# A bias added by one more product, expert variants in another order of code, and a residual one quarter later

## The chip, the cores and the metric

One core of one Trainium2 chip. The metric is the device time of one execution in microseconds; the kernel is timed in several runs, and one further execution is profiled.

## What is computed

A gated cross-attention block with a mixture of experts behind it, over x of 8 x 512 tokens with 512 channels and a context of 8 x 512 x 384, all float32:

```python
x = x + tanh(g_xattn) * (attention(layernorm(x), ctx) @ Wo + bo)     # 16 heads of 32, softmax over 512 keys
logits = layernorm(x) @ router_w.T; probs = softmax(logits)          # 8 experts, each token goes to the best one
h = gelu(buf[e] @ w1[e] + b1[e]); eo = h @ w2[e] + b2[e]             # buf[e]: up to 768 tokens of expert e; 512 -> 2048 -> 512
x = x + tanh(g_ffn) * eo[chosen, place] * chosen_p                   # tokens beyond 768 get nothing
```

Products are made of exact parts: a float32 operand is split into a high part that TensorE takes exactly and the rest ("low"), and a product is low x high + high x low + high x high.

## The kernel before

There are two blocks of code, one after the other; in each of them every engine has a program written out by hand, in steps, and waits on semaphores.

**Attention.** Heads go in groups of four, 32 groups of 16 tiles; step s of the list does score tile s, the turned score of s - 22, and the weighing of s - 27. Into these steps "fills" are placed (PLAN, ENDING and `later`): projections, transposes, and from step BASE + 47 on the output projections "y", four row tiles in each of eight batches, 16 steps a batch. A y fill is three parts (steps), each of four products of 128x512 into a PSUM bank: low x high, high x low, high x high. After the last score (step 512) only y and what follows it is left, "the tail": for each batch DVE blends the attention's rows (`blend`, L791), ACT and DVE split them (`split_high` L664, `split_low` L796), PE makes y, DVE adds gate * y to the residual (L739), takes statistics, and normalises for the router, and SP stores the rows. In DVE's program the blends and splits of batch b + 1 stand among the y's of batch b.

The bias: the fill "bias" makes bv @ Wo in PSUM, DVE adds bo and multiplies by the gate (L731, L734), and POOL adds the result to each tile of the residual, after the residual's load (`add_bias`, L427, steps 46 to 49 of a batch). DVE's y waits for that addition (`biased`). POOL's other work in these steps is the clipping of the probabilities (L422) and a reciprocal root (L64, L66).

**Experts.** The eight experts come one after the other. An expert's tokens are gathered into six row tiles of 128, in the order TILE_PLACE, so that an expert with n filled tiles uses the first n of (0, 1, 3, 4, 2, 5). The hidden width is cut into four quarters c. PE's order is up 0, up 1, down 0, up 2, down 1, up 3, down 2, down 3 (`products`, L1157 and L1174). An up quarter is 8 groups of 12 products, each with half of the tokens; a down quarter is 12 products of 128x512 a tile, accumulated over the quarters in one PSUM bank for each tile. Among the down products of quarter 2 the next expert's rows are transposed (`turn`, L1140).

Behind each pair of up groups ACT takes the gelu (L1280), DVE splits it (`hh` L1379, `hl` L1388) and splits a piece of the coming weights (L1314, L1319). The gelu has two buffers, so ACT waits for `hl` of two groups before, and PE for ACT. At the end of the first quarter DVE makes the residual (`residual`, L1345 to L1359): g * b2 + row for six tiles, with the choice of the indices for the next gather and for the scatter. POOL's gather for the next expert (L1088, six indirect DMAs) waits for the residual (`res_done`), since it writes over the same rows; DVE normalises the gathered rows after the third quarter (L1325). At the end `finish` (L1361) adds the down result to the residual, tile by tile, and POOL scatters the tile (L1094).

PE's program has four variants of an expert, for 3, 4, 5 and 6 used tiles, chosen by two nested tests on the number that the router has counted (`expert`, L1197): the code of each variant is some 550 to 700 products long. The order of the code is: first test, second test, four tiles, three tiles, third test, five tiles, six tiles.

Of the kernel before, what the change touches and what calls it, by code (L numbers as in the profile page):

```python
# [80 lines left out]
def attention(nc, keep, early, Wo, x, ctx_in, Wq, bq, Wk, bk, Wv, attn_dram, rows_dram):  # L81
# [83 lines left out]
    with ExitStack() as ctx:  # L165
# [50 lines left out]
        ptmp = sb("ptmp", [P, T])  # L216
        prs = sb("prs", [P, T])
        padrow = sb("padrow", [1, W])
        att_free = sb("att_free", [P, CT, S])
        laid = lambda name, over: nc.alloc_sbuf_tensor_at(name, [P, CT, S], F32, offset=offset[over])  # L220
        res = [laid(f"res{i}", over) for i, over in enumerate(("wk", "cT", "qs0", "ks1"))]
# [56 lines left out]
        att_high = sem("att_high")  # L278
        att_low = sem("att_low")
        res_in = [sem(f"res_in{i}") for i in range(4)]  # L280
        biased = sem("biased")
        stored = [sem(f"stored{i}") for i in range(4)]
        pstats_done = sem("pstats_done")
        paggr_done = sem("paggr_done")
# [129 lines left out]
        @block.gpsimd  # L414
        def _(pool):
            def deviation(b):
                pool.wait_ge(aggr_done, (b + 1) * T)
                pool_rsqrt(pool, keep, rsqrt_done, b * 2, mv[:, :, 1], r0[:])

            def clip(n):  # L420
                pool.wait_ge(exp_done, (n + 1) * HG)
                pool.tensor_scalar(prob[n % QUADS][:], prob[n % QUADS][:], 1.0, EXP_FLOOR, ALU.min, ALU.max).then_inc(clipped, 1)  # L422

            def add_bias(b, t):
                pool.wait_ge(res_in[b % 4], 16 * (b // 4 + 1))
                pool.wait_ge(bias_set, 1)
                pool.tensor_tensor(res[b % 4][:, t, :], res[b % 4][:, t, :], bo_b[:], ALU.add).then_inc(biased, 1)  # L427

            def row_deviation(b):
                pool.wait_ge(paggr_done, (b + 1) * T)  # L430
                pool.wait_ge(pnewton, 4 * b)
                pool_rsqrt(pool, keep, prsqrt_done, 2 * b, pmv[:, :, 1], pr0[:])

            pool.memset(padrow[:], 0.0).then_inc(pad_made, 1)
            pool.memset(rwT[:], 0.0).then_inc(rwT_cleared, 1)
            pool.wait_ge(pad_made, 1)
            pool.wait_ge(rwT_cleared, 1)
            pool.dma_start(rows_dram[N:N + 1, :], padrow[:]).then_inc(pad_out, 16)
            for i in range(SLOTS):
                pool.memset(f32(ks[i][R3:R3 + 1, :, :]), -1.0).then_inc(minus_made, 1)  # L440
            pool.wait_ge(minus_made, SLOTS)
            pool.wait_ge(keep["made"], MADE)
            deviation(0)
            for s in range(LAST):
                if s % BT == 16 and s // BT + 1 < B:
                    deviation(s // BT + 1)
                u = s - TURN
                if 0 <= u < TILES and u % HG == HG - 1:
                    clip(u // HG)
                for b in range(B):  # L450
                    if 0 <= s - BASE - 16 * b - 46 < T:
                        add_bias(b, s - BASE - 16 * b - 46)
                    if s == BASE + 16 * b + 65:
                        row_deviation(b)
            pool.wait_ge(pad_out, 16)

        @block.tensor
        def _(pe):
            def fill(i, part, parts):
# [59 lines left out]
                elif kind == "nan":  # L519
                    pe.wait_ge(nan_s, 1)  # L520
                    last = pe.matmul(bank[:, 0:1], ones[:], nan_row[:], start=True, stop=True)
                elif kind == "y":
                    if n == 0 and part == 0:
                        pe.wait_ge(wo_low, CT)
                        pe.wait_ge(att_low, CT * (b + 1))
                    a, w = ((low_part, woh), (high_part, wol), (high_part, woh))[part]
                    for g in range(CT):
                        last = pe.matmul(bank[:], a[b % 2][:, g, n * P:(n + 1) * P], w[:, g, :],
                                         start=(part == 0 and g == 0), stop=(part == 2 and g == CT - 1))
                elif kind == "t":  # L530
                    pe.wait_ge(pxn_done, T * (b + 1))
                    for t in range(T):
                        last = pe.transpose(bank[:, t * P:(t + 1) * P], pxn[b % 2][:, t, n * P:(n + 1) * P], ident[:])
                elif kind == "logits":
                    pe.wait_ge(fill_high, highs(place["t", CT - 1, b]))
                    for c in range(CT):
                        last = pe.matmul(bank[c * STRIP:(c + 1) * STRIP, :], rwT[:, c, :], pxT[:, c, :], start=True, stop=True)
                else:
                    pe.wait_ge(pick_made, 1)
                    pe.wait_ge(fill_high, highs(place["logits", 0, b]))  # L540
                    for t in range(T):
                        last = pe.matmul(bank[:, t * E:(t + 1) * E], lT[:, t * P:(t + 1) * P], pick[:, 0:E], start=True, stop=True)
# [154 lines left out]
        def _(dve):  # L697
# [20 lines left out]
            def low(i):  # L718
# [10 lines left out]
                if kind == "bias":  # L729
                    dve.wait_ge(fill_full, i + 1)  # L730
                    dve.tensor_tensor(bo_b[:], bank[:], bo_b[:], ALU.add).then_inc(fill_low, 1)  # L731
                    dve.wait_ge(fill_low, lows(i))
                    dve.wait_ge(gate_done, 1)
                    dve.tensor_scalar(bo_b[:], bo_b[:], gate[:, 0:1], None, ALU.mult).then_inc(bias_set, 1)  # L734
                    return
                if kind == "y":
                    dve.wait_ge(biased, T * b + n + 1)
                    dve.wait_ge(fill_full, i + 1)
                    dve.scalar_tensor_tensor(out=res[b % 4][:, n, :], in0=bank[:], scalar=gate[:, 0:1], in1=res[b % 4][:, n, :],  # L739
                                             op0=ALU.mult, op1=ALU.add).then_inc(fill_low, 1)  # L740
# [155 lines left out]


TILE_PLACE = (0, 1, 3, 4, 2, 5)


def experts(nc, keep, w1, b1, w2, b2, rows_dram, out, CAP):
# [13 lines left out]
    with ExitStack() as ctx:  # L915
# [158 lines left out]
        def _(pool):  # L1074
# [14 lines left out]
                                            bounds_check=N, oob_is_err=False).then_inc(rows_in[k], 16)  # L1089

            def scatter(e):
                for k in range(ST):
                    wait_apart(pool, keep, out_done, e * ST, k + 1)
                    pool.indirect_dma_start(out, bass.IndirectOffsetOnAxis(ap=idx_s[:, k:k + 1], axis=0), res[:, k, :], None,  # L1094
                                            bounds_check=N - 1, oob_is_err=False).then_inc(scattered, 16)

# [26 lines left out]
        def _(pe):  # L1123
# [19 lines left out]
            def up(e, c, banks):  # L1143
                s = c % 2
                wait(pe, w1l_done, e * CH * CT, (c + 1) * CT)
                for n in range(UP):
# [11 lines left out]
                                             start=(i == 0 and k == 0), stop=(i == 2 and k == CT - 1))  # L1158
                    last.then_inc(up_full, 1)

            def down(e, c, banks, more=False):


# [1 line left out]
                wait(pe, hl_done, e * CH * FT, (c + 1) * FT)  # L1165
                wait(pe, w2l_done, e * CH * FT, (c + 1) * FT)
                for k in banks:
                    if c == 0:

                        wait(pe, out_done, e * ST, k + 1 - ST)  # L1170
                    parts = ((hl[s], w2h[s]), (hh[s], w2l[s]), (hh[s], w2h[s]))
                    for i, (h, w) in enumerate(parts):
                        for f in range(FT):
                            last = pe.matmul(y_bank[k][:], h[:, f, k * P:(k + 1) * P], w[:, f, :],  # L1174
                                             start=(c == 0 and i == 0 and f == 0), stop=(c == CH - 1 and i == 2 and f == FT - 1))
                    if c == CH - 1:

                        last.then_inc(y_full, min([n for n in banks if n > k], default=ST) - k)
                    elif k == banks[-1]:
                        last.then_inc(down_done, 1)  # L1180
                    if more and c == CH - 2:
# [2 lines left out]
                            turn(e + 1, n)  # L1184

            def products(e, more, used):
                banks = sorted(TILE_PLACE[:used])
                up(e, 0, banks)
                up(e, 1, banks)
                down(e, 0, banks)  # L1190
# [6 lines left out]
            def expert(e, more):  # L1197

                used = filled[e]
                with pe.If(used < ST - 1):  # L1200
                    with pe.If(used > ST - 3):
                        products(e, more, ST - 2)
                    with pe.Else():
                        products(e, more, ST - 3)
                with pe.Else():
                    with pe.If(used < ST):
                        products(e, more, ST - 1)
                    with pe.Else():
                        products(e, more, ST)


            pe.wait_ge(b1_in, 16)
# [95 lines left out]
        def _(dve):  # L1308
# [50 lines left out]
                                             op0=ALU.mult, op1=ALU.add).then_inc(res_done, 1)  # L1359

            def finish(e):  # L1361
                for k in range(ST):
                    wait(dve, y_full, e * ST, k + 1)
                    wait(dve, res_done, e * ST, k + 1)
                    dve.scalar_tensor_tensor(out=res[:, k, :], in0=y_bank[k][:], scalar=gp[:, k:k + 1], in1=res[:, k, :],  # L1365
                                             op0=ALU.mult, op1=ALU.add).then_inc(out_done, 1)

            def expert(e, more):
                for c in range(CH):
                    s = c % 2  # L1370
                    for f in range(FT):
# [14 lines left out]
                            w1_low(*nxt, 2 * f + 1)  # L1386
                        wait(dve, hh_done, e * CH * FT, c * FT + f + 1)
                        dve.tensor_tensor(hl[s][:, f, :], gel[f % 2][:], f32(hh[s][:, f, :]), ALU.subtract).then_inc(hl_done, 1)  # L1388
                    if c == 0:
                        residual(e, more)  # L1390
                    if c == 2 and more:
                        normalise(e + 1)
# [74 lines left out]
def program(nc, x, ctx_768, g_xattn, g_ffn, Wq, bq, Wk, bk, Wv, bv, Wo, bo, router_w, w1, b1, w2, b2, out):  # L1467
# [8 lines left out]
    with ExitStack() as ctx:  # L1476
        def sb(name, shape, dt=F32):
# [14 lines left out]
        }  # L1492

        early_ctx = ctx.enter_context(ExitStack())
        early = {name: early_ctx.enter_context(nc.sbuf_tensor(name, shape, F32)) for name, shape in (
            ("wo", [P, CT, C]), ("bvT", [P, CT]), ("bo_b", [P, C]), ("gate", [P, 1]), ("rw", [E, C]))}
        early["w_in"] = ctx.enter_context(nc.semaphore("b_w_in"))
        made = keep["made"] = ctx.enter_context(nc.semaphore("made"))
        keep["passed"] = ctx.enter_context(nc.semaphore("passed"))
# [43 lines left out]
```

## Time and profile before

| what | us |
|---|---|
| three timed runs: median, lowest, highest | 1988.55, 1986.46, 1990.6 |
| the profiled execution, its own time | 1984.08 |
| its span from the first to the last instruction | 1982.4 |
| PE busy | 1804.4 |
| DVE, ACT, POOL busy | 1183.0, 752.9, 469.8 |

The profiled execution is 4.5 us under the median, and 1.7 us of its time lie outside the span. The attention block ends at about 1034 us; the first product of the first expert starts at 1080.84 us, the last one of the last expert ends at 1969.83. A busy PE is not a PE at its peak: the granted clock (2.4 or 1.2 GHz, shown as a mean share of the former) stands beside it. "issue" in the chain of waits is time for which the profile shows nothing that the engine waited for.

### The profile page before, as it was taken

The numbers are of one execution on the slowest core, as the hardware profiler recorded it, in microseconds if no ns is written. First come the engines' busy times: TensorE is split into PE (matmuls) and PEld (weight loads), VectorE is DVE, ScalarE is ACT, GpSimd is POOL, SyncE is SP. The second block draws the span as 40 slices with busy tenths as digits, with TensorE's granted clock in tenths as the row PEclk, the third lists the DMA queues.
The fourth block names the chain that finished last, engine by engine and source line by source line (L and its number), as shares of the span: only waits on it lengthen the run. The fifth ranks groups of instructions, "written<-read, shape, count | busy, mean of one in ns | idle before, by whom it ended". The sixth has DMA issues, their size and how long they took to land. (4 is left out here: it accounts for less than half of the span.)

```text
span 1982.4 us, 27313 instructions
## 1 busy us (share of the span) xinstructions
PE 1804.4 (91%) x10317; PEld 1355.5 (68%) x10317; DVE 1183.0 (60%) x2040; ACT 752.9 (38%) x1425; POOL 469.8 (24%) x320
## 2 busy tenths in 40 slices
PE   3899999999999999998874999999999999997997
PEld 2555555555555556555654988889888888886996
DVE  3667666666767675778865645554554536465521
ACT  2244544444544444533331423433333325252320
POOL 1132233323232322244321203030131203121001
PEclk9899999999999999999996999999999999999999
DMA  6444545454545434623334634232232414242200
GB/s 207 128 134 134 139 128 144 113 150 115 144 108 154 119 100 112 177 95 134 135 126 124 223 112 141 91 108 100 87 123 86 144 59 142 91 130 94 86 22 32
DMA packets 127997, 237.49 MB, mean 120 GB/s; under 512 B 16711, under 2 KB 21447, under 8 KB 127824
## 3 DMA queue, kind: packets, MB, share of 16 engines
q1 hardware_dynamic: 120144, 214.36, 35.6%
q0 software_dynamic: 7712, 21.09, 3.3%
q8 instruction: 108, 1.77, 0.4%
q14 instruction: 33, 0.27, 0.0%
HBM read 176.35 MB, written 71.63 MB: 125 GB/s over the span
## 5 line engine op out<-in xcount | busy, mean ns | idle before, releaser
L772 DVE TENSOR_REDUCE top<-score_bank 128x1 f32<-128x512 f32 x512 | 348.3, 688 | 268.5 <-PE score_bank L553 268.2
L681 ACT ACTIVATE prob<-turn_bank 128x512 f32<-128x512 f32 x512 | 301.4, 597 | 399.0 <-PE turn_bank L564 398.2
L422 POOL TENSOR_SCALAR prob<-prob 128x2048 f32<-128x2048 f32 x128 | 243.1, 1900 | 567.0 <-ACT prob L681 567.0
L1280 ACT ACTIVATE gel<-up_bank,b1s 128x384 f32<-128x384 f32 x256 | 149.1, 582 | 480.7 <-PE up_bank L1157 459.0
L553 PE MATMUL score_bank<-ks,qs 96*128 96x512 f32 x512 | 231.5, 454 | 37.7 <-DVE top L772 21.3
L1379 DVE CAST hh<-gel 128x768 fp32r<-128x768 f32 x128 | 72.1, 563 | 298.1 <-ACT gel L1280 297.2
L1157 PE MATMUL up_bank<-gTh,w1l 128*128 128x256 f32 (+1 forms) x1024 | 187.5, 306 | 38.0 <-issue 25.8
L553 PEld LDWEIGHTS score_bank<-ks,qs 96*128 96x128 f32 x512 | 98.1, 192 | 172.3 <-issue 103.0
L564 PE MATMUL turn_bank<-qs,ks 97*128 97x512 f32 x512 | 206.9, 404 | 1.0 <-DMA qs<-shift_dram 0.9
L1157 PEld LDWEIGHTS up_bank<-gTh,w1l 128*128 128x128 f32 x1024 | 158.5, 194 | 43.5 <-issue 28.0
L1094 POOL DMA_INDIRECT out<-res,idx_s x48 | 47.5, 990 | 592.5 <-DVE res L1365 587.4
L1157 PE MATMUL up_bank<-gTl,w1h 128*128 128x256 f32 (+1 forms) x1024 | 184.5, 303 | 0.0
L1157 PE MATMUL up_bank<-gTh,w1h 128*128 128x256 f32 (+1 forms) x1024 | 183.2, 301 | 0.0
L1174 PE MATMUL ey_bank<-w2h,hl 128*128 128x512 f32 x576 | 159.9, 399 | 0.0
L1174 PE MATMUL ey_bank<-w2l,hh 128*128 128x512 f32 x576 | 157.6, 395 | 0.0
L1174 PE MATMUL ey_bank<-w2h,hh 128*128 128x512 f32 x576 | 157.6, 395 | 0.0
L1157 PEld LDWEIGHTS up_bank<-gTl,w1h 128*128 128x128 f32 x1024 | 156.5, 193 | 0.0
L1157 PEld LDWEIGHTS up_bank<-gTh,w1h 128*128 128x128 f32 x1024 | 155.7, 192 | 0.0
L578 PE MATMUL att_bank<-prob,v 128*32 128x512 f32 x1024 | 141.9, 627 | 0.0
L581 PE MATMUL sum_bank<-prob,ones 128*32 128x512 f32 x1024 | 135.9, 603 | 0.0
L1088 POOL DMA_INDIRECT xg<-rows_dram,idx_g x42 | 94.8, 2257 | 171.0 <-DVE res L1358 160.3
L1174 PEld LDWEIGHTS ey_bank<-w2h,hh 128*128 128x128 f32 x576 | 107.9, 187 | 26.5
(233 smaller groups left out, 2543.7 us busy)
## 6 DMA issues: line engine op xcount, KB each, us to landing
w1s<-in_L_ffn_w SPq DMA_DIRECT2D x32, 1024.0 KB, 5.0
w2s<-in_L_ffn_w SPq DMA_DIRECT2D x32, 1024.0 KB, 5.2
qs<-parts_q SPq DMA_DIRECT2D x96, 256.0 KB, 4.0
ks<-parts_k SPq DMA_DIRECT2D x96, 256.0 KB, 4.9
xn<-in_x SPq DMA_DIRECT2D x8, 1024.0 KB, 6.6
parts_q<-qh SPq DMA_DIRECT2D x32, 256.0 KB, 2.1
parts_q<-ql SPq DMA_DIRECT2D x32, 256.0 KB, 2.4
parts_k<-kh SPq DMA_DIRECT2D x32, 256.0 KB, 2.6
```

What stands on the lines that cost most here:

```text
L422: pool.tensor_scalar(prob[n % QUADS][:], prob[n % QUADS][:], 1.0, EXP_FLOOR, ALU.min, ALU.max).then_inc(clipped, 1)
L553: pe.matmul(score_bank[s % 2][:], qs[g % SLOTS][0:R3, j, t * P:(t + 1) * P], ks[g % SLOTS][0:R3, j, :], start=True, stop=True).then_inc(sc ...
L564: pe.matmul(turn_bank[u % 2][:], ks[g % SLOTS][0:R3 + 1, j, k * P:(k + 1) * P], qs[g % SLOTS][0:R3 + 1, j, :], start=True, stop=True).then ...
L578: pe.matmul(att_bank[j * D:(j + 1) * D, :], v[:, k, h * D:(h + 1) * D], prob[n % QUADS][:, j, :], start=(k == 0), stop=(k == T - 1))
L581: last = pe.matmul(sum_bank[j * D:(j + 1) * D, :], ones[:, 0:D], prob[n % QUADS][:, j, :], start=(k == 0), stop=(k == T - 1))
L681: act.activation(prob[n % QUADS][:, j, :], turn_bank[u % 2][:], ACT.Exp).then_inc(exp_done, 1)
L772: dve.tensor_reduce(top[g % 2][:, n:n + 1], score_bank[s % 2][:], AX_X, ALU.max).then_inc(top_done, 1)
L1088: pool.indirect_dma_start(xg[:, k, :], None, rows_dram, bass.IndirectOffsetOnAxis(ap=idx_g[:, k:k + 1], axis=0), bounds_check=N, oob_is_er ...
L1157: last = pe.matmul(up_bank[n % 2][:, 0:width], w[:, k, f * P:(f + 1) * P], t[:, k, half * HALF:half * HALF + width], start=(i == 0 and k = ...
L1174: last = pe.matmul(y_bank[k][:], h[:, f, k * P:(k + 1) * P], w[:, f, :], start=(c == 0 and i == 0 and f == 0), stop=(c == CH - 1 and i == ...
L1280: act.activation(gel[f % 2][:, half * HALF:(half + 1) * HALF], up_bank[n % 2][:, 0:HALF], ACT.Gelu, bias=b1s[:, c * FT + f:c * FT + f + 1] ...
L1379: dve.tensor_copy(hh[s][:, f, :], gel[f % 2][:]).then_inc(hh_done, 1)
```

## The change

Three things, told by the diff in this order.

The bias goes into y as a product. DVE splits the bias (bv @ Wo + bo, no longer multiplied by the gate) into `bias_rows`, whose upper 64 rows hold the high part and whose lower 64 the rest; `share` is 2/128 everywhere. One more product of a y fill, share x bias_rows, adds the bias to each row. POOL's `add_bias` is gone, and DVE waits for the residual's load at the first y of a batch. `bias_rows` lies where `wo` was, so DVE waits for the last split of Wo first.

The variants stand behind three tests that follow each other, and the order of the code becomes: three tests, six tiles, three tiles, five tiles, four tiles, common tile. The last down tile of the last quarter, tile 3 (`COMMON`), which every variant has, is taken out of the variants and stands once, behind them. The tiles of a down quarter, the finishing and the scatter go in the order 0, 1, 2, 4, 5, 3 (DOWN_ORDER); `finish` waits for the whole residual at once.

DVE makes the residual after the second quarter instead of the first.

```diff
-            def add_bias(b, t):
-                pool.wait_ge(res_in[b % 4], 16 * (b // 4 + 1))
-                pool.wait_ge(bias_set, 1)
-                pool.tensor_tensor(res[b % 4][:, t, :], res[b % 4][:, t, :], bo_b[:], ALU.add).then_inc(biased, 1)
...
+            pool.memset(f32(share[:]), 2.0 / P).then_inc(share_made, 1)
...
-                                         start=(part == 0 and g == 0), stop=(part == 2 and g == CT - 1))
+                                         start=(part == 0 and g == 0), stop=False)
+                    if part == 2:
+                        if n == 0 and b == 0:
+                            pe.wait_ge(share_made, 1)
+                            pe.wait_ge(bias_set, 2)
+                        last = pe.matmul(bank[:], share[:], bias_rows[:], start=False, stop=True)
...
-                    dve.wait_ge(gate_done, 1)
-                    dve.tensor_scalar(bo_b[:], bo_b[:], gate[:, 0:1], None, ALU.mult).then_inc(bias_set, 1)
+                    dve.wait_ge(wo_low, CT)
+                    dve.tensor_copy(bias_rows[:], bo_b[:]).then_inc(bias_set, 1)
+                    dve.wait_ge(bias_set, 1)
+                    low_rows = slice(P // 2, P)
+                    dve.tensor_tensor(bias_rows[low_rows, :], bo_b[low_rows, :], f32(bias_rows[low_rows, :]),
+                                      ALU.subtract).then_inc(bias_set, 1)
                     return
                 if kind == "y":
-                    dve.wait_ge(biased, T * b + n + 1)
+                    if n == 0:
+                        dve.wait_ge(res_in[b % 4], 16 * (b // 4 + 1))
+                    if n == 0 and b == 0:
+                        dve.wait_ge(gate_done, 1)
...
+DOWN_ORDER = (0, 1, 2, 4, 5, 3)
+COMMON = DOWN_ORDER[-1]
...
-                for k in range(ST):
-                    wait_apart(pool, keep, out_done, e * ST, k + 1)
+                for n, k in enumerate(DOWN_ORDER):
+                    wait_apart(pool, keep, out_done, e * ST, n + 1)
...
+            def down_tile(c, k):
+                s = c % 2
+                parts = ((hl[s], w2h[s]), (hh[s], w2l[s]), (hh[s], w2h[s]))
+                for i, (h, w) in enumerate(parts):
+                    for f in range(FT):
+                        last = pe.matmul(y_bank[k][:], h[:, f, k * P:(k + 1) * P], w[:, f, :],
+                                         start=(c == 0 and i == 0 and f == 0), stop=(c == CH - 1 and i == 2 and f == FT - 1))
+                return last
...
                 for k in banks:
+                    if c == CH - 1 and k == COMMON:
+                        continue
...
-                banks = sorted(TILE_PLACE[:used])
+                banks = [k for k in DOWN_ORDER if k in TILE_PLACE[:used]]
...
-                with pe.If(used < ST - 1):
-                    with pe.If(used > ST - 3):
-                        products(e, more, ST - 2)
+                with pe.If(used != ST - 2):
+                    with pe.If(used != ST - 1):
+                        with pe.If(used > ST - 1):
+                            products(e, more, ST)
+                        with pe.Else():
+                            products(e, more, ST - 3)
                     with pe.Else():
-                        products(e, more, ST - 3)
+                        products(e, more, ST - 1)
                 with pe.Else():
-                    with pe.If(used < ST):
-                        products(e, more, ST - 1)
-                    with pe.Else():
-                        products(e, more, ST)
+                    products(e, more, ST - 2)
+                down_tile(CH - 1, COMMON).then_inc(y_full, 1)
...
-                for k in range(ST):
-                    wait(dve, y_full, e * ST, k + 1)
-                    wait(dve, res_done, e * ST, k + 1)
+                wait(dve, res_done, e * ST, ST)
+                for n, k in enumerate(DOWN_ORDER):
+                    wait(dve, y_full, e * ST, n + 1)
...
-                    if c == 0:
+                    if c == 1:
                         residual(e, more)
```

## Rows read from the trace of the kernel before

**Rows 1.** The page's first part: busy time, share of the span, instructions.

```profile
PE 1804.4 (91%) x10317; PEld 1355.5 (68%) x10317; DVE 1183.0 (60%) x2040; ACT 752.9 (38%) x1425; POOL 469.8 (24%) x320
```

**Rows 2.** The chain of waits, expert stage: start, us, what.

```profile
1126.05 13.97 PE up_bank L1157 x96
...
1167.99 2.80 PE ey_bank L1174 x12
...
1181.81 16.80 PE ey_bank L1174 x72
1198.61 11.32 PE up_bank L1157 x96
...
1259.04 11.30 PE up_bank L1157 x96
...
1295.36 4.23 issue
...
1513.43 4.51 issue
...
1731.79 4.07 issue
...
1824.51 9.18 issue
...
1886.11 16.65 PE up_bank L1157 x96
```

**Rows 3.** Windows: experts' first two quarters; length, busy per engine, PE clock, DMA.

```profile
1198.61:1225.33 26.72, 24.20 (x193) 23.99 (x193) 23.98 (x39) 16.50 (x30) 8.69 (x3) 0.94 0.38 122
...
sum 205.47, PE 194.34 PEld 193.12 DVE 159.40 ACT 115.34 POOL 44.00; mean PE 27.76 PEld 27.59 DVE 22.77 ACT 16.48 POOL 6.29
```

**Rows 4.** List of waits, PE, expert stage: us in total, times, longest.

```profile
PE up_bank L1157 <- ACT gel L1280: 12.2, 8, 2.5
```

**Rows 5.** Timeline of DVE and POOL in expert 1: start, us, instruction, idle before.

```profile
1213.65 4.06 DVE L1358 SCALAR_TENSOR_TENSOR res<-b2b,gp,xg 128x512 f32<-128x512 f32 x6
...
1218.60 7.65 POOL L1088 DMA_INDIRECT xg<-rows_dram,idx_g  x1 [16.14 <-DVE res L1358]
...
1232.54 1.00 POOL L1088 DMA_INDIRECT xg<-rows_dram,idx_g  x1 [0.30 <-issue]
...
1251.03 2.83 DVE L1325 TENSOR_SCALAR exn<-xg 128x512 f32<-128x512 f32 x6
```

**Rows 6.** List of waits, PE, 840 to 1034 us: us in total, times, longest.

```profile
PE proj_bank L528 <- DVE ks L796: 5.9, 2, 3.2
PE score_bank L528 <- DVE xTl L796: 4.3, 2, 2.5
PE proj_bank L528 <- DVE xTl L796: 3.2, 1, 3.2
PE proj_bank L528 <- DVE res L739: 2.8, 1, 2.8
```

**Rows 7.** Line L796: shortest, median, longest in ns.

```profile
L796 DVE TENSOR_TENSOR xTl<-xn,xTh x16: 667/1154/2406, 834.3 to 988.5; 128x512 fp32r<-128x512 f32 x16
```

**Rows 8.** Timeline of DVE and POOL in the tail: start, us, instruction, idle before.

```profile
968.10 1.87 DVE L796 TENSOR_TENSOR ks<-att_free,qs 128x512 fp32r<-128x512 f32 x3
...
1001.87 4.73 POOL L427 TENSOR_TENSOR res<-res,bo_b 128x512 f32<-128x512 f32 x3 [8.26 <-DMA res<-in_x]
1002.62 4.53 DVE L796 TENSOR_TENSOR ks<-att_free,qs 128x512 fp32r<-128x512 f32 x3
```

**Rows 9.** Windows: a first y twice, a late batch; columns as in rows 3.

```profile
970.68:975.13 4.45, 4.45 (x12) 3.44 (x13) 1.05 (x5) 0.00 (x0) 2.48 (x3) 0.62 0.82 250
989.32:992.19 2.87, 2.87 (x13) 2.28 (x14) 1.59 (x6) 0.00 (x0) 1.06 (x2) 1.00 0.52 198
...
989.32:1007.29 17.97, 15.25 (x80) 11.68 (x81) 16.23 (x31) 5.38 (x10) 7.21 (x6) 1.00 0.51 176
```

**Rows 10.** The page's DMA issues: count, us from issue to landing.

```profile
xg<-rows_dram,idx_g POOLq DMA_INDIRECT x42, 6.1
```

More of the change, by code:

```diff
@@ L218, in attention @@
         padrow = sb("padrow", [1, W])
+        share = sb("share", [P, P], F32R)
+        bias_rows = nc.alloc_sbuf_tensor_at("bias_rows", [P, C], F32R, offset=early["wo_offset"])
         att_free = sb("att_free", [P, CT, S])
@@ L280, in attention @@
         res_in = [sem(f"res_in{i}") for i in range(4)]
-        biased = sem("biased")
+        share_made = sem("share_made")
         stored = [sem(f"stored{i}") for i in range(4)]
@@ L450, in _ @@
                 for b in range(B):
-                    if 0 <= s - BASE - 16 * b - 46 < T:
-                        add_bias(b, s - BASE - 16 * b - 46)
                     if s == BASE + 16 * b + 65:
@@ L1167, in down @@
                 for k in banks:
+                    if c == CH - 1 and k == COMMON:
+                        continue
+                    turn_no = DOWN_ORDER.index(k)
                     if c == 0:
[L1170 to L1175, printed above, removed]
+                        wait(pe, out_done, e * ST, turn_no + 1 - ST)
+                    last = down_tile(c, k)
                     if c == CH - 1:
-                        last.then_inc(y_full, min([n for n in banks if n > k], default=ST) - k)
+                        following = DOWN_ORDER.index(banks[banks.index(k) + 1])
+                        last.then_inc(y_full, following - turn_no)
                     elif k == banks[-1]:
@@ L1494, in program @@
         early_ctx = ctx.enter_context(ExitStack())
+        wo_offset = nc.sbuf_base
         early = {name: early_ctx.enter_context(nc.sbuf_tensor(name, shape, F32)) for name, shape in (
             ("wo", [P, CT, C]), ("bvT", [P, CT]), ("bo_b", [P, C]), ("gate", [P, 1]), ("rw", [E, C]))}
+        early["wo_offset"] = wo_offset
         early["w_in"] = ctx.enter_context(nc.semaphore("b_w_in"))
```

## The prediction

> **What bounds the kernel now.** The page's first part comes first: PE is busy for 91% of the span [rows 1], so the question is where it is not, and what it does at less than full rate. The chain of waits answers for the expert stage (1080.8 to 1969.8 us). Its down groups have 60, 48, 60, 48, 60, 48, 36 and 72 products at 12 a tile, so the experts use 5, 4, 5, 4, 5, 4, 3 and 6 row tiles. Between experts it names "issue" four times: 4.23, 4.51, 4.07 and 9.18 us, 22.0 in all, and after a five-tile expert nothing: one ends at 1181.81 + 16.80, the next begins at 1198.61 [rows 2].
>
> Then the windows over each expert's first two quarters (two up products back to back). At full rate a quarter takes 11.30 us with three or four tiles, 13.97 with five, 16.65 with six [rows 2]. For experts 1 to 7 that is 4 x 22.6 + 2 x 27.94 + 33.3 = 179.6; they took 205.5, with PE busy for 194.3 [rows 3]. So 11.1 us are idle and 14.8 are work at the lower clock (granted 0.94 of full in the row shown: part at 1.2 GHz, part at 2.4). The list of waits puts the idle time to ACT's gelu [rows 4]; the timeline shows why: at the end of the first quarter DVE spends 4.06 us on six residual instructions while PE's second quarter is waiting for gelu, and gelu for DVE [rows 5]. With three or four tiles that idles PE 2.52 us, with five 0.5.
>
> In the attention's tail (845 to 1034 us) the output projection "y" of each batch waits for DVE at its first part: 5.9 + 4.3 + 3.2 + 2.8 = 16.2 us at six places [rows 6]. DVE is late because of POOL: the bias addition (L427, 32 times) runs while DVE splits the next batch, and the split (L796) takes 0.667 us at best and 2.406 at worst [rows 7]. Three splits take 1.87 us when POOL is still, 4.53 when three bias additions stand over them [rows 8]. After three of the six waits PE works at 0.62 to 0.67 of the clock, part at 1.2 and part at 2.4 GHz: the same product takes 4.45 us instead of 2.87 [rows 9].
>
> **The change, part by part.**
>
> Bias as a product. One product of 128x512 is added to each of 32 y tiles: 12 such take 2.80 us [rows 2], so 0.233 each, 7.5 us, all on PE's path there. Removed are POOL's 32 additions. Without them the excess on DVE between a batch's third y and the last split is gone: 2 to 3 us a batch, as in 4.53 against 1.87 [rows 8], which is what PE waits. At one place the clip (L422, which stays) holds DVE as well, and I keep 0.5 us of idle. So 15.7 of 16.2 idle, and the lower clock behind three waits (1.6 + 1.2 + 1.5, read like rows 9, 4.3). 7.5 - 15.7 - 4.3 = **-12.5**. Bounds: below, also the one wait that the clip causes and its low clock, about -18; above, DVE stays late for another reason and the products lie partly in its idle time, +3. I take -12.5, because each wait's last DVE row stands in or right behind a bias addition. DVE now waits for the residual's load itself, at a batch's first y; POOL waited for that load at its own first addition, and began at 1001.87 for a y of PE's from 1007.29 [rows 8, 9], so the wait is over 5 us early and free; queued behind it on DVE would be the batch statistics and the next split. The making of bias_rows adds about 0.7 us of DVE once, hidden by PE's work.
>
> Variants. A jump is needed wherever the path taken is not the next code. Before: into a four-tile expert from a five-tile one 1 jump (over the six-tile code), 4 to 5 two, 4 to 3 two, 3 to 6 three. The idle times fit p per jump, less h of queued products that hide the first: 2p - h = 4.27 (mean of three), 3p - h = 9.18, so p = 4.9, h = 5.5, and one jump gives less than nothing, as seen [rows 2]. After: a four-tile expert is last in the code, falls into the common tile, and one jump leads on: 4 to 5, 4 to 3: nothing. From three tiles one jump to the common tile, and the six-tile code is next to the tests: nothing. At the end, one jump before the last tile: hidden. All 22.0 us go. But 5 to 4 now has two jumps, with 12 products between them that give back at most 2.8 us: 2 x 4.9 - 5.5 - 2.8 = 1.5 if they queue at once, 4.9 if the second jump is met only when they end. I take 2.3, nearer to the first, as the sequencer is otherwise h ahead of PE. Three times: +6.9.
>
> The Trainium skill, "Runtime: NRT & Kernel Launch" (section "Instruction fetch mechanics"), says that a taken branch whose target lies outside the fetched window stalls until the fetch has come. That gives the jumps a price, as the trace does, but by it alone each of them would be paid in full and the sum would be rival A's; the trace agrees only from the second jump on.
>
> Residual. Six DVE instructions and three small ones (4.6 us in all) move behind the second quarter, where PE does a down product of 8.4 us or more (2.80 a tile) before it needs DVE. So the 11.1 us of idle go, and nothing is late until the gather. The rows for the next expert are gathered on POOL behind the residual: six issues in 14.9 us [rows 5], landing 6.1 later [rows 10]. For four tiles, from the expert's start: two quarters 22.6, DVE's last group 3.2 (the normalisation at 1251.03 follows the third quarter's end, 11.2 before 1259.04, by as much), residual 4.6, so it starts at 30.4 and has landed at 51.4. DVE comes to the normalisation at 1251.03 - 1198.61 less the stall of 26.7 - 22.6 = 4.1 us [rows 3], so at 48.3, waits up to a microsecond for the last tile, and is done by 52.2. It is next needed 3 us after the fourth quarter begins (1259.04 [rows 2]; 56.3 on this scale), at 59: 7 us to spare; with three tiles, whose two down products are 2.8 shorter each, 1.5. Queued behind DVE there are the casts of the fourth quarter, and PE behind those. I count 1 us in all for this and for weight loads that meet the second quarter sooner.
>
> Lower clock in the expert stage: 14.8 us over eight idle times (four crossings, four of 2.52), 1.85 each; three remain, 5.6.
>
> Experts: -22.0 + 6.9 - 11.1 - 14.8 + 5.6 + 1 = **-34.4**. With the tail: **-47**. The profiled execution's own 1984.08 becomes 1937. Its time is 4.5 us under the median of the runs shown (1988.55), against which I forecast **1941.5**.
>
> **The rivals.**
> A. Each jump stalls wherever it stands. By the paths above there are 13 before (1 into the first expert, 3 x 1, 2 x 2, 2, 3) and 12 after (1, 3 x 2, 2 x 1, 1, 1, 1 at the end). 22.0 x 12/13 = 20.3 us of idle stay in place of 6.9, and with them about 2 us more of low clock: 1957. Against it: three crossings with one jump and no idle time. This is what the Trainium skill's rule on branches comes to.
> B. The tail gains nothing, DVE's own work being late next: the -12.5 falls away, up to +3: 1954 to 1957. For it: in a late batch of 17.97 us DVE is busy for 16.23, PE for 15.25 [rows 9]. Against it: 2.7 of DVE's time there is excess, and 13.5 lies under PE's 15.25 + 0.9.
> C. The residual's stall comes back in the third quarter, or the gather holds DVE: 11.1 idle and half of the low clock: 1960.
> D. Slower. The gather's first issue takes 7.65 us, the others about 1.0 [rows 5]. If, in the new place, the first four take so long, the rows land 20 us later, 13 past the 7 to spare, for seven experts 90 us: 2032. It decides for slower from three extra long ones on; with two the loss (44) stays below the gain. In the rows every gather has one long issue, never two.
>
> **How the numbers follow.** Forecast 0.62, A 0.12, B 0.12, C 0.10, D 0.04. The forecast's own range: crossings at 1.5 without low clock (-8) and the tail at -18 give 1928; crossings at 4.9 (+8) and half of the tail's gain (+6) give 1955. The range goes to 1924 below, for gaps smaller than the fit, and to 1962 above, which takes in A, B and most of C. A change of 0.2% (4 us) is about what can be told from none; every case but D gains over 0.2%, D loses: 0.94 faster, 0.02 same (several of A to C at once), 0.04 slower.
>
> **What would show it.** Right: no L427, and L796 under 0.8 us outside the clips; y's waits for DVE under 3 us in sum; no "issue" in the chain at 4 to 5, 4 to 3 and 3 to 6, and 1.5 to 5 us at 5 to 4; the first two quarters at 22.6 with four tiles and no crossing gap; the gather starting 30 us into an expert and the normalisation not waiting. Wrong: idle time of 4 us or more at 5 to 4, waits on "xg" before the normalisation, y waiting for its rows.

## The result and the profile after

The changed kernel takes 1936.63 us (median of four runs, 1935.74 to 1937.34), the kernel before 1988.86 beside it: ratio 0.9746, 95% interval 0.9723 to 0.977. The forecast was 1941.5 with a range of 1924 to 1962. The profiled execution has 1935.74 us, its span 1933.8, 48.6 less than before.

Where the 48.6 us lie is best read by stages. The tail is taken from DVE's first split of a blended batch to POOL's first instruction of the experts; the experts 1 to 7 from the end of expert 0's last down product to that of expert 7:

| | start of the tail, us | tail | to expert 1 | experts 1 to 7 |
|---|---|---|---|---|
| before | 834.3 | 199.9 | 164.4 | 771.2 |
| after | 838.0 | 186.0 | 166.3 | 730.9 |
| difference | +3.7 | -13.9 | +1.9 | -40.3 |

The code ahead of the tail is the same but for one memset of POOL. Over the fourteen executions read here the tail starts between 833.0 and 840.3 us, so 3.7 us there is scatter, and a stage has to be compared with a stage, not a time of the clock with another.

**The tail.** Windows over the tail (length, busy time of PE, PEld, DVE, ACT, POOL with their instructions, PE clock, DMA share, GB/s), first of the kernel before:

```profile
834.30:1034.22 199.92, 172.33 (x904) 114.89 (x903) 157.99 (x282) 65.74 (x121) 79.77 (x60) 0.95 0.36 123
```

and of the kernel after:

```profile
838.00:1024.02 186.02, 176.12 (x936) 119.05 (x935) 137.18 (x283) 65.74 (x121) 32.01 (x27) 0.96 0.40 132
```

PE has 32 products more and is busy 3.8 us longer, but idle for 9.9 us instead of 27.6. POOL lost 47.8 us of work, and DVE 20.8 us although it makes the same instructions and one more. The split's line (shortest/median/longest in ns; [rows 7] before) and PE's waits (after [rows 6]) show it:

```profile
L804 DVE TENSOR_TENSOR xTl<-xn,xTh x16: 670/681/2376, 838.0 to 977.7; 128x512 fp32r<-128x512 f32 x16
```

```profile
PE proj_bank L524 <- DVE xTl L804: 0.7, 1, 0.7
```

The median split fell from 1154 to 681 ns, and y's waits for DVE from 16.2 us to 0.7.

**The experts.** The chain of waits (start, us, what; [rows 2] before):

```profile
1070.99 2.43 issue
...
1190.29 1.53 issue
...
1272.65 11.20 PE ey_bank L1176 x48
1283.85 27.95 PE up_bank L1167 x192
...
1398.37 1.19 issue
...
1606.08 1.44 issue
1607.88 3.00 issue
1610.88 23.90 PE up_bank L1167 x191
...
1779.05 8.40 PE ey_bank L1176 x36
1787.45 33.28 PE up_bank L1167 x192
```

From four to five and from three to six tiles one row ends where the next begins; from four to three it is so too (1693.61 + 11.20, and 1704.81). From five to four there are 1.53, 1.19 and 1.44 us, and 3.00 more behind a single product. Windows over the first two quarters, crossings included (as [rows 3]; the sum is over experts 1 to 7):

```profile
1190.29:1213.83 23.54, 22.00 (x194) 22.03 (x194) 18.48 (x29) 16.59 (x30) 1.97 (x2) 1.00 0.39 129
...
1606.08:1634.78 28.70, 24.26 (x193) 24.20 (x194) 18.52 (x29) 16.55 (x30) 1.96 (x2) 0.94 0.32 110
...
sum 187.21, PE 180.04 PEld 180.04 DVE 131.53 ACT 115.98 POOL 15.72; mean PE 25.72 PEld 25.72 DVE 18.79 ACT 16.57 POOL 2.25
```

PE is busy for 180.04 us, where full rate makes 179.6 and before it was 194.34 [rows 3]; all idle time in these windows is that of the crossings, 187.21 - 180.04 = 7.2. So the 40.3 us are 22.0 - 7.2 = 14.8 of idle crossings, 11.1 of waits for gelu and 14.3 of work at the lower clock. The last term has scatter: in a second execution of the same kernel ("changed kernel again" below) PE is busy for 182.88 us in these windows, so there it is 11.5. DVE and POOL in expert 1 ([rows 5] before):

```profile
1217.87 4.07 DVE L1378 SCALAR_TENSOR_TENSOR res<-b2b,gp,xg 128x512 f32<-128x512 f32 x6 [0.22 <-issue]
...
1222.83 1.05 POOL L1098 DMA_INDIRECT xg<-rows_dram,idx_g  x1 [29.97 <-DVE res L1378]
...
1228.59 0.56 DVE L1399 CAST hh<-gel 128x768 fp32r<-128x768 f32 x1 [6.66 <-ACT gel L1300]
...
1239.53 2.82 DVE L1345 TENSOR_SCALAR exn<-xg 128x512 f32<-128x512 f32 x6
```

Behind the residual DVE is idle for 6.66 us; the gather's first issue takes 1.05 us, not 7.65, and the six are out in 7.8 us.

### The profile page after: what moved, and what is told of

It is laid out like the page before. It is cut to its first block and busy times, and to the rows that moved or that the text cites. A ratio compares the mean times of both kernels' runs of the same rounds, so it can differ in the third digit from the quotient of the medians.

```text
span 1933.8 us, 27243 instructions
## 1 busy us (share of the span) xinstructions
PE 1798.7 (93%) x10349; PEld 1347.6 (70%) x10349; DVE 1164.6 (60%) x2041; ACT 752.9 (39%) x1425; POOL 371.0 (19%) x289
## 3 DMA queue, kind: packets, MB, share of 16 engines
q8 instruction: 105, 1.72, 0.4%
## 5 line engine op out<-in xcount | busy, mean ns | idle before, releaser
L1167 PE MATMUL up_bank<-gTh,w1l 128*128 128x256 f32 (+1 forms) x1024 | 181.6, 299 | 12.7 <-issue 12.5
L1167 PE MATMUL up_bank<-gTl,w1h 128*128 128x256 f32 (+1 forms) x1024 | 180.5, 298 | 0.0
L1167 PEld LDWEIGHTS up_bank<-gTh,w1l 128*128 128x128 f32 x1024 | 153.9, 189 | 16.7 <-issue 14.5
L1167 PEld LDWEIGHTS up_bank<-gTl,w1h 128*128 128x128 f32 x1024 | 152.6, 189 | 0.0
L1176 PEld LDWEIGHTS ey_bank<-w2l,hh 128*128 128x128 f32 x576 | 108.1, 188 | 26.3
```

What stands on the lines that cost most here:

```text
L1167: last = pe.matmul(up_bank[n % 2][:, 0:width], w[:, k, f * P:(f + 1) * P], t[:, k, half * HALF:half * HALF + width], start=(i == 0 and k = ...
```

## The experiments

All were made from the changed kernel, except for one that says so. Ratios are to the kernel before, timed on the same chip in the same set; the stages are of the profiled execution.

| | median us | ratio (95%) | tail | to expert 1 | experts 1 to 7 |
|---|---|---|---|---|---|
| changed kernel again | 1935.2 | 0.9738 (0.9722 to 0.9755) | 184.8 | 166.0 | 733.7 |
| bias by POOL | 1955.3 | 0.9835 (0.9812 to 0.9859) | 201.4 | 163.9 | 736.0 |
| residual first | 1953.74 | 0.983 (0.9805 to 0.9855) | 186.0 | 166.3 | 751.9 |
| variants as before | 1955.86 | 0.9842 (0.9819 to 0.9866) | 186.3 | 164.0 | 755.7 |
| no common tile | 1948.26 | 0.9801 (0.9778 to 0.9824) | 185.1 | 162.7 | 748.3 |
| two common tiles | 1924.49 | 0.9694 (0.9672 to 0.9716) | 185.2 | 162.5 | 726.3 |
| code shifted | 1928.15 | 0.9712 (0.9689 to 0.9735) | 184.9 | 163.7 | 729.1 |
| two bias products | 1931.18 | 0.9721 (0.9697 to 0.9745) | 192.7 | 162.8 | 728.0 |
| DVE busy at the gather | 1940.02 | 0.9769 (0.9746 to 0.9791) | 185.5 | 166.3 | 736.6 |
| POOL adds beside | 1943.87 | 0.9771 (0.9752 to 0.979) | 193.8 | 165.1 | 733.7 |
| bias alone, on before | 1972.86 | 0.992 (0.9902 to 0.9938) | 185.6 | 163.8 | 771.9 |
| two common tiles, shifted | 1923.54 | 0.9683 (0.9665 to 0.9701) | 186.3 | 163.3 | 725.7 |

**Bias by POOL.** The bias part undone:

```diff
-                        last = pe.matmul(bank[:], share[:], bias_rows[:], start=False, stop=True)
...
+                pool.tensor_tensor(res[b % 4][:, t, :], res[b % 4][:, t, :], bo_b[:], ALU.add).then_inc(biased, 1)
```

> The changed kernel with its bias part undone: POOL adds the bias again, no product. Theory (POOL's additions slow DVE's splits, y waits for DVE): the attention block ends 10 to 12 us later, the six waits of y for DVE are back at 14 to 17 us in sum, three splits under bias additions take over 4 us; 1946 to 1950 us. Rival B (the tail gains nothing from this part, its gain lies elsewhere): 1929 to 1938 us, the waits staying under 3 us.

PE's waits in the tail, then the last stretch of it in a window:

```profile
PE proj_bank L531 <- DVE ks L799: 5.5, 2, 3.4
PE score_bank L531 <- DVE xTl L799: 4.5, 2, 2.7
PE proj_bank L531 <- DVE xTl L799: 3.2, 1, 3.2
PE proj_bank L531 <- DVE res L742: 1.6, 1, 1.6
```

```profile
1005.20:1038.82 33.62, 27.32 (x136) 20.24 (x136) 14.80 (x40) 7.93 (x16) 4.89 (x6) 0.79 0.17 63
```

The waits are back, 14.8 us, at the places of [rows 6]: the theory holds and B falls. The loss of 18 us is larger than the 10 to 14 expected. 15.4 lie in the tail, some 5 of them in the last stretch, at 0.79 of the clock, partly 1.2 GHz (why in this execution stays open; before, the same 136 products took 22.25 us there at 1.00). 5.1 (2.3 against the repeat) lie in the experts, whose code was not touched, only moved by 32 products; "code shifted" takes that up.

**Bias alone, on before.** The same part in the kernel before, with nothing else changed.

> The kernel before with the bias product alone; variants, order of code and residual as before. Theory: the tail is 12 to 15 us shorter, the experts' idle times are as before within 2 us: 1972 to 1976 us, ratio 0.992 to 0.994. Rival B: 1984 us or more.

14.1 us faster; the tail is 14.3 shorter, the experts as before (771.9). This sizes the part without the others: -14, not -12.5.

**Two bias products.**

```diff
+                        pe.matmul(bank[:], share[:], bias_rows[:], start=False, stop=False)
                         last = pe.matmul(bank[:], share[:], bias_rows[:], start=False, stop=True)
```

> The changed kernel with two bias products of half the share in each of the 32 y tiles instead of one. If PE is what sets the tail after the change, each adds 0.233 us: the tail is 7.5 us longer, 1943 to 1945 us. If DVE still sets it in part, the second product lies in idle time: 1936 to 1940 us.

The tail grew by 6.7 us (7.9 against the repeat), as PE's own cost of 7.5 says: PE sets the tail now. The whole time did not follow (1931.18, below both expectations): the tail began 5 us earlier by scatter, and 6.4 us were won behind the tail, where the code had only moved.

**POOL adds beside.** The 32 additions in their old places, into a spare tile:

```diff
+                pool.tensor_tensor(spare[:], bo_b[:], bo_b[:], ALU.add).then_inc(beside, 1)
```

> The changed kernel, bias product and all, with POOL making 32 additions of 128x512 in the old places into a spare tile that nobody reads or waits for. If the tail's waits came from POOL and DVE working at the same time, the splits are slow again (up to 2.4 us), y waits for DVE 14 to 17 us in sum, and the tail is 13 us or more longer than in the changed kernel: 1950 to 1958 us. If they came from y's wait for the additions, the tail stays as it is: 1934 to 1940 us.

DVE and POOL late in the tail, then PE's waits:

```profile
995.44 1.47 POOL L433 TENSOR_TENSOR spare<-bo_b 128x512 f32<-128x512 f32 x1 [8.57 <-DMA res<-in_x]
...
995.94 1.52 DVE L815 TENSOR_TENSOR ks<-att_free,qs 128x512 fp32r<-128x512 f32 x1
```

```profile
PE proj_bank L535 <- DVE ks L815: 3.0, 2, 2.1
PE score_bank L535 <- DVE xTl L815: 2.5, 2, 1.6
PE proj_bank L535 <- DVE xTl L815: 1.6, 1, 1.6
```

Between the two expectations. A split beside an addition takes 1.52 us instead of 0.67 with no dependence between them, 7.1 us of waits are back, and the tail is 8 to 9 us longer: working at the same time is a cause by itself. The Trainium skill, "SBUF — State Buffer" (section "Who interferes with whom"), says that a DVE instruction with two SBUF inputs contends with a GpSimd instruction that reads SBUF; the rows agree for this pair. The rows also show what the other half is made of. In both kernels a split that began beside an addition ended 0.55 us after it (here 997.46 against 996.91), 12 times of 12 before and 15 of 15 here, and the 32 splits of the tail take 34.3 us of DVE in each, against 24.1 in the changed kernel. So the splits are as slow as before. But the blends are not: 20.3 us here and 20.1 in the changed kernel, 27.7 before, where blends beside additions took up to 1.84 us instead of 0.74. And before, a y waited for an addition once, 2.7 us; here none did. Why blends run beside these additions at full speed is not shown; the additions differ from the old ones in that they read one tile twice and write a spare one, and they took 1.27 us on average, against 1.55.

**Residual first.**

```diff
-                    if c == 1:
+                    if c == 0:
                         residual(e, more)
```

> The changed kernel with the residual back behind the first quarter. Theory: PE's second quarter waits for gelu again, 2.5 us with three or four tiles and 0.5 with five, 11 us in sum, and runs about 7 us at the lower clock behind these waits; 1952 to 1957 us. Rival C's other side (the residual's stall was only moved, so undoing it costs little): 1936 to 1942 us. For the gather: if its long first issue comes from DVE being busy, it takes over 7 us again here; if it comes from something else, 1.0 us as in the changed kernel.

The windows' sum over the first two quarters of experts 1 to 7 (without crossings), and the gather in expert 1:

```profile
sum 200.58, PE 189.12 PEld 187.90 DVE 159.25 ACT 115.12 POOL 51.22; mean PE 27.02 PEld 26.84 DVE 22.75 ACT 16.45 POOL 7.32
```

```profile
1211.74 7.66 POOL L1098 DMA_INDIRECT xg<-rows_dram,idx_g  x1 [18.78 <-DVE res L1378]
```

As the theory has it: 11.5 us idle, 9.5 of lower clock, 21.0 in the experts; C falls. The long first issue is back with it.

**DVE busy at the gather.**

```diff
+                for n in range(10):
...
+                    dve.tensor_tensor(spare[n % 2][:], ident[:].unsqueeze(1).to_broadcast([P, CT, P]), ...)
```

> The changed kernel with ten more subtractions of 128x512 on DVE right behind the residual, some 7 us, while POOL issues the next expert's gather. If the gather's first issue is long because DVE works beside it, it takes 5 us or more here instead of 1.0; if it is long for another reason, it stays at 1.0. By the prediction's 7 us to spare (two more than counted, since the gather came out shorter), the time stays within 4 us of the changed kernel's, 1934 to 1941 us; if the margin is smaller, the normalisation or the third quarter is late: 1945 us or more.

The timeline in expert 1 (four tiles), then expert 6 (three):

```profile
1225.26 6.05 POOL L1100 DMA_INDIRECT xg<-rows_dram,idx_g  x1 [30.62 <-DVE res L1380]
...
1740.89 16.23 POOL L1100 DMA_INDIRECT xg<-rows_dram,idx_g  x1 [28.64 <-DVE res L1380]
...
1755.25 0.95 DVE L1414 TENSOR_TENSOR hl<-gel,hh 128x768 fp32r<-128x768 f32 x1
1764.13 3.85 DVE L1347 TENSOR_SCALAR exn<-xg 128x512 f32<-128x512 f32 x6 [7.93 <-DMA xg<-rows_dram,idx_g]
```

The first issue is held until DVE has a gap: in expert 1 to 1231.31 (DVE idle from 1230.39), in expert 6 to 1757.12, since DVE's casts and subtractions followed the additional work without one until 1756.20. Before, the 7.65 us of [rows 5] end at 1226.25 in the same way, after a gap of DVE at 1225.33. The five behind it take 1.0 to 1.8 us each even beside a busy DVE. With four tiles that costs nothing; with three DVE waits 7.93 us for the rows and PE 2.1 for gelu: the margin there was indeed the small one.

**Variants as before.** Nested tests, tiles in the order 0 to 5, no common tile.

> The changed kernel with the variants as before: two nested tests, no common tile, tiles in the order 0 to 5. Theory (price per jump past the first): idle crossings of 4.2 us three times and 9.2 once in place of 1.5, 1.2 and 4.4: 15 us of idle more, and 4 to 6 us of work at the lower clock; 1953 to 1958 us. Rival A (each jump stalls wherever it stands, 13 against 12): about 1939 us.

```profile
1281.21 4.66 issue
...
1799.56 9.34 issue
```

The chain (first and last of four) has the idle crossings of [rows 2] again, at the same places: 4.66, 4.69, 4.75 and 9.34, 23.4 us in sum. The experts take 24.8 us more: 16.3 of idle time, where 15 were expected, and 8.5 of lower clock, where 4 to 6 were. A, at 2 us, falls.

**No common tile.**

```diff
-                down_tile(CH - 1, COMMON).then_inc(y_full, 1)
```

> The changed kernel with adjoining tests and its order of code, but the last tile inside each variant. From five to four tiles the two jumps then stand next to each other. Theory (the 12 products of the common tile give back part of a jump): these three crossings idle 2p - h = 4.3 us each, 12.9 in place of the 7.2 measured with the common tile, and some 2 to 5 us of lower clock; all others still 0; 1942 to 1948 us. Rival (the order of code and tests alone does it, the common tile nothing): 1935 to 1938 us.

```profile
1185.05 4.65 issue
1191.11 1.89 issue
...
1400.97 4.34 issue
...
1616.07 4.03 issue
...
1717.04 1.23 issue
```

Two adjoining jumps idle PE for 4.03 to 4.65 us, 2p - h = 4.3; with 12 products between them 1.2 to 1.5. That is 2.6 to 3.2 less, about the 2.8 us of those products. The small rows (1.89, 1.23) stand some products behind a jump, where no further jump is; with them the time, 1948.26, lies just above the 1942 to 1948 expected.

**Code shifted; the changed kernel again.** 12 more transposes ahead of the experts, and no edit at all:

```diff
-            for k in TILE_PLACE[ST - 3:]:
+            for k in TILE_PLACE[ST - 3:] * 2:
```

> The changed kernel with 12 more transposes on PE ahead of the experts, where PE waits for the router anyway: the code of the experts lies at other addresses and is otherwise the same. If the idle times left at the crossings (1.5, 1.2 and 1.4 + 3.0 us) are the price of the jumps alone, they stay as they are; if they depend on where a jump's target lies in what is fetched at once, they change by a microsecond or more each, and the 3.0 us go or stand elsewhere. 1933 to 1941 us either way.

> The changed kernel once more, beside the others of this set. If the 3.0 us of idle after the third crossing from five to four tiles comes from where the code lies, it stands at the same place with the same length, and so do the 1.5, 1.2 and 1.4; if from the memory's traffic of one execution, they differ. Ratio to the kernel before 0.972 to 0.977.

The chain of the shifted kernel, then of the repeat:

```profile
1184.51 1.14 issue
1392.18 1.43 issue
1601.01 1.79 issue
```

```profile
1065.26 2.66 issue
1184.79 1.57 issue
1393.77 1.22 issue
1602.39 1.36 issue
1604.11 2.93 issue
```

The repeat has every idle time at its place, also the 2.4 to 2.7 us between two products of expert 0 (1070.99 in the first profile). Three more kernels here have PE's program unchanged (residual first, DVE busy, POOL adds beside); all have 2.6 to 2.9 us at the third crossing. With 12 transposes ahead both are gone, and the three jumps' own 1.1 to 1.8 us remain; at 1928.15 us the time is below the 1933 to 1941 expected. With 32 products fewer ahead ("bias by POOL") idle times of 1.86 and 2.54 us stand at other places, behind products. The queue of instruction packets shows when code was fetched; in the first profile of the changed kernel, in 1603 to 1604 and in 1608 to 1609 us (packets, MB, share):

```profile
q8 instruction: 2, 0.03, 23.3%
...
q8 instruction: 1, 0.02, 5.5%
```

The 105 packets of an execution carry 1.72 MB, 16.4 KB each. Two packets run at 1603, ahead of the crossing, and the next one at 1608, within the 3.00 us of idle that stand behind a single product. At the other two crossings of this kernel and at all three of the shifted one, a packet also runs 1.7 to 2.3 us behind the crossing, but while PE works: the packet by itself does not idle PE. This fits a variant whose code begins one product ahead of the end of what was fetched, so that PE would have nothing to do until the packet lands; that is argued and not shown, since no run here puts the code there on purpose. The Trainium skill, "Runtime: NRT & Kernel Launch" (section "Instruction fetch mechanics"), says that code is fetched in blocks of 16 KiB, one behind the other; the packets agree.

**Two common tiles, and the same shifted.** Tiles 1 and 3 behind the variants:

```diff
-DOWN_ORDER = (0, 1, 2, 4, 5, 3)
-COMMON = DOWN_ORDER[-1]
+DOWN_ORDER = (0, 2, 4, 5, 1, 3)
+COMMON = DOWN_ORDER[-2:]
```

> The changed kernel with two tiles (1 and 3) in the common part behind the variants, in the order 0, 2, 4, 5, 1, 3. Theory (products between two jumps give back part of the second jump's price): from five to four tiles 24 products, 5.6 us, lie between the jumps; 2 x 4.9 - 5.5 - 5.6 is below nothing, so the 7.2 us of idle in these three crossings go; 1927 to 1931 us. Rival (what is left there is not the price of the jumps but where the code happens to be cut for fetching): idle times of 1 to 3 us stay, in other places; 1933 to 1940 us.

> The kernel with two common tiles, with the 12 more transposes ahead of the experts. If the 24 products between the two jumps hide them wherever the code lies, the three crossings from five to four tiles have no idle time here either, and the time is that of the kernel with two common tiles within 4 us; if their idle time was nothing by luck of the place, 1 to 3 us come back at each.

The chain of the unshifted kernel at the end of expert 6, then of the shifted one at the first and the third crossing:

```profile
1767.89 0.43 issue
...
1769.98 1.83 issue
```

```profile
1184.07 1.04 issue
...
1597.70 1.23 issue
```

Unshifted, the three crossings have no idle time; 2.3 us (0.43 and 1.83) stand at the end of expert 6, where the code for three tiles jumps to the common part. Shifted, the first has none either, but 1.04 us stand nine products behind it; the second has none, the third 1.23. So the 24 products hide the second jump wholly or all but a microsecond, and that last microsecond changes with the place of the code. Either way 2.3 us of idle are left of 7.2, and the kernel is 9 to 12 us faster than the changed one (0.9694 and 0.9683 against 0.9738 and 0.9746, the intervals apart). The unshifted one, at 1924.49 us, is faster than both of its expectations. Not all of that is the second tile's: the shifted kernel with one common tile, without the 3.0 us behind the third crossing, has 0.9712, and its interval overlaps with those of both. Against it the second tile is worth 4 to 6 us by the ratios, not clear of noise.

## Why the prediction was right, step by step

**Tail: -12.5 forecast, -13.9 measured** (-14.3 alone). The products cost what they should (a second set of 32 added 6.7 to 7.9 us, 7.5 forecast). y's idle fell by 15.5 of 16.2 (15.7 forecast), and the median split came to 0.68 us. PE is busy 3.8 us longer (7.5 - 4.3 = 3.2 forecast); idle time outside of y's waits fell as well, which brings the fall in idle time to 17.7 in all. The lower clock's share has scatter: in the repeat PE is busy only 0.8 us longer than before and idle for 15.9 less, 15.1 in sum. DVE's wait for the residual's load shows nowhere.

**Crossings: 6.9 forecast, 7.2 measured, but made up otherwise.** The fit 2p - h, and the 12 products' 2.8 us given back, held: 4.0 to 4.7 without them, 1.2 to 1.5 with, 0 to 1.2 with 24. I took 2.3, between the bounds 1.5 and 4.9; the lower bound was the right one. The step that I did not have is the place of the code: 3.00 us behind a single product, and 2.43 in expert 0. It is no price of a jump as p is; a shift of the code by 12 transposes removes it. The step from the fit to "three times 2.3" was thus right in its sum by luck: an error of 2.7 one way and 3.0 the other.

**Residual: -11.1 forecast and measured;** undone, 11.5 of idle are back.

**Lower clock: 5.6 forecast to remain, 0.4 measured, 3.3 in the repeat.** This term was mis-sized, and in the first profile it is most of the 5.9 us by which the experts did better than -34.4 (3.1 in the repeat, by its 733.7). I gave every idle crossing 1.85 us, an average over idle times of 2.5 to 9.2. Behind 1.53 and 1.19 us of idle the granted clock is 1.00; behind 1.44 and 3.00 close together it is 0.94, and 0.88 in the repeat. In the shifted kernel 1.79 us alone were followed by 0.93 (1602.80 to 1627.19). And in the kernel before, the same 2.52 us of idle were followed by 0.90 in expert 1 (1220.91 to 1235) and by 1.00 in expert 3 (1440.31 to 1455): the length of an idle time alone did not decide, so a price for each idle time was the wrong form for this term.

**Gather: 14.9 us forecast for six issues, 7.8 measured.** I carried the long first issue over to the new place. It belongs to a busy DVE, and behind the second quarter DVE is idle. The start (30.4 us into an expert forecast, 32.5 measured, with the crossing's 1.5) held; the normalisation began at 49.2 without a wait, where I had up to a microsecond. The 1 us for loads and gather did not show. D's condition, several long issues in one gather, never came, even with DVE made busy; but its mechanism is real, and one issue of 16.23 us was enough to spend the margin with three tiles.

**Sum.** -47 forecast, -48.6 measured by the span, of which +3.7 is scatter ahead of the tail and +1.9 the stage behind it. The two stages that the forecast is about gave -54.2, so that the sum came this near is in part luck too. The medians differ by 52.2, since the profiled execution of before (1984.08) lay 4.8 under the median of 1988.86 and that of after 0.9 under its own. A stayed out (one jump at a crossing still costs nothing), B and C too.

Open: why blends were held by the old additions and not by the spare ones; how the place of the code makes PE idle; and the 0.79 of the clock at the end of one tail.

## What to carry to other kernels

Put work that keeps an in-order engine waiting onto the engine that has the room, and look for a second cost of the removed work in the lines of its neighbours: here 32 additions took some 48 us of their engine, for which DVE's y waited once, 2.7 us, and they cost DVE's splits and blends the time that PE waited for. Where PE's program branches, count the queued work between one jump and the next, and put code that all variants share there until it covers the second one. Compare stages, not times of the clock, and expect a few microseconds from where the code lies whenever an edit moves it.

## What the runs showed of the hardware that was not expected

- The same PE program idles at the same places in every execution (2.6 to 3.0 us behind one product at one crossing, five executions of five), and 12 instructions more ahead of it remove this. Of three edits in the attention alone that move this code, two changed the time of the experts by 2 to 6 us and one by 0.7; two executions of one kernel differ by 2.8.
- POOL's first indirect issue lasted until 0.9 us into DVE's next gap, 6.05 to 16.23 us over a chain of DVE instructions, and not only over one of them; the next five were not held. With DVE idle it took 1.05.
- A split of DVE that began beside an addition of POOL ended 0.55 us after that addition, 43 times of 44 in three kernels; a split by itself takes 0.67.
- PE shows 1.00 of the clock behind idle times of 1.2 and 1.5 us, and 0.94 or 0.88 over a quarter pair behind 4.3 to 4.4 us in two pieces, in two executions of one kernel. Behind the same 2.52 us it shows 0.90 once and 1.00 once.
